# Cross-attention scores: one fp32 product of 32 rows in place of bf16 parts

**Trace summary.** The page is one execution under the profiler, slowest core; times in us unless marked ns, Lnnn a source line. Parts: engine busy times, 40 slices in busy tenths (PEclk is TensorE's granted clock), DMA queues, the critical chain, the costliest instruction groups (busy, mean ns, idle before and its releaser), DMA issues. The chain is left out here.

```text
span 620.6 us, 11015 instructions; the slowest of 8 cores (612.0 to 620.6 us)
## 1 busy us (share of the span) xinstructions
PE 471.1 (76%) x3768; PEld 285.8 (46%) x3768; DVE 355.0 (57%) x926; ACT 335.1 (54%) x964; POOL 153.7 (25%) x177
## 2 busy tenths in 40 slices
PE   4409737989889899889898896578966898655961
PEld 2304313565565565655556655434444443433320
DVE  3703237789888888887887885244243430652232
ACT  1402325787887888888888887321334024531230
POOL 3000004555455455364365353000000000000000
PEclk9999977899999999999999999756988558755685
DMA  7159310000050060042032000010001100010000
GB/s 187 53 175 312 138 32 19 16 19 4 10 193 10 10 194 10 2 140 71 2 115 95 2 26 12 0 35 17 1 9 43 51 1 1 20 50 33 0 1 8
DMA packets 13014, 32.82 MB, mean 53 GB/s; under 512 B 2272, under 2 KB 9056, under 8 KB 11488
## 3 DMA queue, kind: packets, MB, share of 16 engines
q1 hardware_dynamic: 12960, 32.13, 16.5%
HBM read 27.27 MB, written 1.70 MB: 47 GB/s over the span
## 5 line engine op out<-in xcount | busy, mean ns | idle before, releaser
L746 DVE TENSOR_REDUCE x_mrow<-banks 128x2 f32<-128x512 f32 x64 | 43.0, 689 | 70.7 <-PE banks L641 70.7
L731 ACT ACTIVATE scratch<-banks 128x512 f32<-128x512 f32 x48 | 28.7, 597 | 101.0 <-PE banks L672 101.0
L1379 ACT ACTIVATE scratch<-banks,l_mn 128x128 f32<-128x128 f32 x192 | 67.5, 370 | 0.3 <-DVE l_mn L1495 0.3
L1435 POOL TENSOR_TENSOR scratch<-scratch 128x512 f32<-128x512 f32 x48 | 60.9, 1270 | 17.7 <-DVE scratch L1467 17.7
L1226 PE MATMUL banks<-l_wa,l_y 128*128 128x512 f32 x96 | 52.3, 627 | 15.2 <-ACT scratch L1350 9.0
L1442 POOL TENSOR_TENSOR scratch<-scratch,l_rn 128x256 f32<-128x256 f32 x48 | 38.3, 797 | 92.4 <-DVE l_rn L1485 92.4
L666 PE MATMUL banks<-x_query_stack,x_key_stack 128*128 128x256 bf16 x128 | 40.7, 332 | 24.1 <-DMA x_query_stack<-x_query_parts_dram 24.1
L1447 POOL TENSOR_TENSOR scratch<-scratch,l_rs 128x256 f32<-128x256 f32 x48 | 40.2, 837 | 40.9 <-DVE l_rs L1501 40.9
L641 PE MATMUL banks<-x_keys_r,qmr 32*128 32x256 f32 x128 | 44.2, 478 | 6.1 <-ACT qmr L722 4.5
L672 PE MATMUL banks<-mt,cb 128*128 128x256 bf16 x128 | 40.9, 335 | 3.5 <-DVE mt L758 3.5
L641 PEld LDWEIGHTS banks<-x_keys_r,qmr 32*128 32x128 f32 x128 | 28.7, 295 | 30.7 <-issue 20.3
(11 more groups left out here) (215 smaller groups left out, 996.9 us busy)
## 6 DMA issues: line engine op xcount, KB each, us to landing
l_wa<-in_wa SPq DMA_DIRECT2D x6, 1536.0 KB, 10.4
l_wf<-in_wf SPq DMA_DIRECT2D x6, 580.5 KB, 9.2
l_wa<-in_wa SPq DMA_DIRECT2D x6, 512.0 KB, 11.4
w<-in_w SPq DMA_DIRECT2D x1, 2368.0 KB, 11.8
x_key_stack<-x_key_parts_dram SPq DMA_DIRECT2D x4, 576.0 KB
x_query_stack<-x_query_parts_dram SPq DMA_DIRECT2D x12, 192.0 KB
l_vm<-scratch SPq DMA_DIRECT2D x24, 96.0 KB, 2.1
cf<-in_cf SPq DMA_DIRECT2D x1, 771.0 KB, 8.3
```

The costliest lines, as they stand in the source:

```text
L746: dve.tensor_reduce(maxima.row[p][:, t, j, 2 * p:2 * p + 2], halves(ring_bank(f"R{r}")), AX.X, ALU.max).then_inc(ring_read.sem, 1)
L1379: ins = act.activation(t.pr[:, N % 2, x, :], r_bank[hh][:, c * P:(c + 1) * P], ACT.Exp, scale=-1.0, bias=t.mn[:, N % 2, x:x + 1], accum_ou ...
L1435: pool.tensor_tensor(qk, ta, tb, ALU.add).then_inc(rotated, 1)
```

**Starting point.**

- time, median of 3: 622.62 us (619.01 to 624.7)
- span of the profiled execution, core 1, the slowest: 620.6 us
- spans of the 8 cores in it: 612.0 to 620.6 us
- busy: TensorE, its weight loads: 471.1 us, 285.8 us
- busy: VectorE, ScalarE, GpSimd: 355.0, 335.1, 153.7 us

**Reference program.**

```python
x = x + g_xattn[l] * cross_attention_l(layernorm(x), ctx)     # l = 0..3, 16 heads of 8
x = x + g_ffn[l]   * ffn_l(layernorm(x))
# cross_attention_l:
q, k, v = y @ Wq, ctx @ Wk, ctx @ Wv          # layers 1 and 3 with biases
if l == 0: q, k = rope(rms_norm(q)), rope(rms_norm(k))
s = q @ k.T / sqrt(8)                         # per head, 256 x 256
# layer 1: a 256 x 256 mask on s; layer 2: a mask of padded keys
o = softmax(s) @ v @ Wo
```

**Modification.** The parts, the stacks, their DRAM tensors and DMAs, and the product that subtracts the maximum are removed. A head's 8 dimensions now lie on 16 rows, so that 16 heads fill two tensors of 128 rows (index p); four tiles of 32 rows hold two heads each. Row 8 of each head is a row of ones in the keys and takes the negated maximum in the queries; row 9 carries the key mask of layer 2. An S item is one fp32 product over 32 rows with 512 columns (two heads side by side, each with zeros in the other's rows). The query, key and rotary projections are done twice (p = 0, 1), the masked queries are made by ScalarE straight from PSUM, once in reduced fp32 and once in fp32, and T turns 512 columns instead of 256. The R, T, S and O items share six banks in TensorE's order. The first weight load grows from 6 to 10 blocks of 128 columns. In layer 2 the product that adds the pad mask to the R items is gone.

```diff
-W_FIRST = 6 * P
+W_FIRST = 10 * P
@@ KeysAndValues
-        pe.matmul(self.keys, g.wm(f"k{l}"), g.ctxT[:, :], start=True, stop=True).then_inc(self.keys_filled, 1)
+        for p in range(2):
+            mm = pe.matmul(self.keys[:, p, :], g.wm(f"k{l}_{p}"), g.ctxT[:, :], start=True, stop=True)
+        mm.then_inc(self.keys_filled, 1)
...
-        self.key_parts.vector(dve)
+        if l == 2:
+            dve.tensor_tensor(self.kv.kr[:, :, :], self.kv.k[:, :, :], g.padrow[:, :].unsqueeze(1).broadcast_to([P, 2, SEQ]), ALU.add)
+        else:
+            dve.tensor_copy(self.kv.kr[:, :, :], self.kv.k[:, :, :])
-class Stacking:
...
-class KeyParts:
...
@@ RopeProjections (all of its operations over [P, 2, SEQ])
+                dve.tensor_scalar(k, k, g.f("maxrow", 1), None, ALU.add).then_inc(self.keys_stored, 1)
+                dve.wait_ge(self.keys_stored, 2)
+                dve.tensor_copy(self.kv.kr[:, :, :], k).then_inc(self.keys_stored, 1)
-SCORE_BANKS, RING_BANKS = 3, 3
+RING_BANKS = 6
+BANKED = [name for name in CROSS_ORDER if name[0] in "RTSO"]
@@ cross_attention, rows
-                if l == 2:
-                    pe.matmul(halves(bank), g.b("selq", HEADS * P)[:, 4 * j * P:4 * j * P + P], g.padrow[:, :].unsqueeze(1).broadcast_to([P, 2, SEQ]),
-                              start=True, stop=False, skip_group_check=True)
                 for x in range(2):
-                    mm = pe.matmul(bank[:, x * SEQ:(x + 1) * SEQ], qmr[lanes, 2 * p + x, t * P:(t + 1) * P], kv.kr[lanes, :],
-                                   start=l not in (1, 2), stop=True, skip_group_check=True)
+                    mm = pe.matmul(bank[:, x * SEQ:(x + 1) * SEQ], qr[lanes, p, x, t * P:(t + 1) * P], kv.kr[lanes, p, :],
+                                   start=l != 1, stop=True, skip_group_check=True)
@@ turn_maxima
-                for t in range(TILES):
-                    mm = pe.transpose(bank[:, t * P:(t + 1) * P], maxima.row[p][:, t, :, :].rearrange("p j i -> p (j i)"),
-                                      g.f("ident"))
+                for x in range(2):
+                    for t in range(TILES):
+                        at = (x * TILES + t) * P
+                        mm = pe.transpose(bank[:, at:at + P], maxima.row[p][:, x, t, :], g.f("ident"))
@@ scores
-                if n == 0:
-                    pe.wait_ge(*stacking.done)
-                    pe.wait_ge(*kv.stacked)
-                    pe.wait_ge(g.cb_loaded, 16)
-                if n >= SCORE_BANKS:
-                    pe.wait_ge(*probs_ready.at(n - SCORE_BANKS + 1))
                 if l == 1:
-                    add_mask(st[:, n % SCORE_BANKS, :], g.mask2[1][:, kc, :])
-                for x in range(2):
-                    h, half = 4 * j + 2 * p + x, st[:, n % SCORE_BANKS, x * SEQ:(x + 1) * SEQ]
-                    pe.matmul(half, kv.stack[:, h, kc * P:(kc + 1) * P], kv.q_stack[:, h, :],
-                              start=l != 1, stop=False, skip_group_check=True)
...
-                    mm = pe.matmul(half, g.cb[:, sel:sel + P], mt[p][:, :], start=False, stop=True, skip_group_check=True)
-                mm.then_inc(scores_ready.sem, 1)
+                    add_mask(bank, g.mask2[1][:, kc, :])
+                pe.matmul(halves(bank), kv.k[lanes, p, kc * P:(kc + 1) * P], qs[p][lanes, :, :],
+                          start=l != 1, stop=True, skip_group_check=True).then_inc(scores_ready.sem, 1)
@@ sync
-            stacking.sync(sp, [s.key_parts.stacking for s in before])
-            if l == 0:
-                load_rest(g, sp)
+        if l == 0:
+            @block.sync
+            def _(sp):
+                load_rest(g, sp)
@@ scalar
-            for i in range(4):
-                ins = act.activation(qmr[:, i, :], q_all[:, :], ACT.Copy, scale=g.f("rowmask", 4)[:, i:i + 1])
+            for to, ready in ((qr, qr_masked), (qf, q_masked)):
+                for p in range(2):
+                    for x in range(2):
+                        mask(to, p, x, ready)
@@ vector
-                chain.link(dve.tensor_scalar(mlo[:, :], turned, -1.0, g.f("lomask", 1), ALU.mult, ALU.mult))
-                dve.scalar_tensor_tensor(out=mt[p][:, :], in0=turned, scalar=-1.0, in1=mlo[:, :],
-                                         op0=ALU.mult, op1=ALU.subtract).then_inc(ring_read.sem, 1)
+                dve.tensor_tensor(qs[p][:, :, :], halves(bank_of(f"T{p}")), qf[:, p, :, :], ALU.add).then_inc(ring_read.sem, 1)
```

More of the change, by code:

```diff
@@ L44 @@
 GELU = "gelu_and_others"
-W_NAMES = (["q0", "q0r", "k0", "k0r", "v0", "o0", "q1", "k1", "v1", "o1", "q2", "k2", "v2", "o2", "q3", "k3", "v3", "o3"]
+W_NAMES = ([f"{n}_{p}" for n in ("k0", "k0r", "q0", "q0r") for p in range(2)] + ["v0", "o0"]
+           + [n for l in (1, 2, 3) for n in (f"q{l}_0", f"q{l}_1", f"k{l}_0", f"k{l}_1", f"v{l}", f"o{l}")]
            + [f"m1_{e}" for e in range(EXPERTS)] + [f"m2_{e}" for e in range(EXPERTS)]
@@ L50 @@
 W_AT = {n: P * i for i, n in enumerate(W_NAMES)}
-W_FIRST = 6 * P
-V_NAMES = (["bq1", "bk1", "bv1", "bo1", "bq3", "bk3", "bv3", "bo3", "qn", "qnr", "kn", "knr", "gamma", "beta", "zero"]
+W_FIRST = 10 * P
+V_NAMES = ([f"bq{l}_{i}" for l in (1, 3) for i in range(4)] + [f"bk{l}_{p}" for l in (1, 2, 3) for p in range(2)]
+           + ["bv1", "bo1", "bv3", "bo3", "qn", "qnr", "kn", "knr", "gamma", "beta"]
            + [f"mb1_{e}" for e in range(EXPERTS)] + [f"mb2_{e}" for e in range(EXPERTS)]
@@ L80, in constants @@
     p = np.arange(P)
[L81 to L84, removed]
+    dim, at_max, at_pad = p % 16 < HD, p % 16 == HD, p % 16 == HD + 1
+    f["headmean"] = ((p[:, None] // 16 == p[None, :] // 16) & dim[:, None]) / HD
+    side = p[:, None] % 32 // 16 == np.arange(2)[None, :]
+    f["rowmask"] = (side & dim[:, None]) * 1.0
+    f["padone"] = (side & at_pad[:, None]) * 1.0
+    f["none"] = np.zeros((P, 2))
+    f["padval"] = at_pad[:, None] * MASKED
+    f["maxrow"] = at_max[:, None] * 1.0
+    f["keyscale"] = np.where(dim, HD ** -0.5, 1.0)[:, None]
     opad = np.zeros((P, 4, 32))
@@ L93, in constants @@
         ang = (t[None, :].astype(np.float32) * fr[d % (HD // 2)][:, None]).astype(np.float64)
+        scale = np.where(dim, scale, 0.0)[:, None]
         f[n + "cos"] = np.cos(ang) * scale
@@ L185, in __init__ @@
         self.mask2 = [sb(n, [P, TILES, SEQ], BF16) for n in ("mask2_q", "mask2_k")]
-        self.parts_dram = {side: nc.dram_tensor(f"x_{side}_parts_dram", (PARTS, HD, HEADS, SEQ), BF16, kind="Internal").ap() for side in ("query", "key")}
         self.scratch = sb("scratch", [P, 16, BANK], F32)
@@ L388, in vector @@
         dve.wait_ge(self.keys_filled, 1)
-        dve.tensor_scalar(self.kv.k[:, :], self.keys, g.vec(f"bk{l}" if l != 2 else "zero"), HD ** -0.5,
-                          ALU.add, ALU.mult).then_inc(self.keys_stored, 1)
+        for p in range(2):
+            ins = dve.tensor_scalar(self.kv.k[:, p, :], self.keys[:, p, :], g.vec(f"bk{l}_{p}"), g.f("keyscale", 1), ALU.add, ALU.mult)
+        ins.then_inc(self.keys_stored, 1)
         dve.wait_ge(self.keys_stored, 1)
-        self.key_parts.vector(dve)
+        if l == 2:
+            dve.tensor_tensor(self.kv.kr[:, :, :], self.kv.k[:, :, :], g.padrow[:, :].unsqueeze(1).broadcast_to([P, 2, SEQ]), ALU.add)
+        else:
+            dve.tensor_copy(self.kv.kr[:, :, :], self.kv.k[:, :, :])
         dve.wait_ge(self.values_filled, 1)
@@ L404, in __init__ @@
     def __init__(self, g):
-        self.k, self.kr = g.sb("x_keys", [P, SEQ], F32), g.sb("x_keys_r", [P, SEQ], F32R)
-        self.parts, self.rest = g.sb("x_key_parts", [P, PARTS, SEQ], BF16), g.sb("x_key_rest", [P, SEQ], F32)
-        self.stack, self.q_stack = g.sb("x_key_stack", [P, HEADS, SEQ], BF16), g.sb("x_query_stack", [P, HEADS, SEQ], BF16)
+        self.k, self.kr = g.sb("x_keys", [P, 2, SEQ], F32), g.sb("x_keys_r", [P, 2, SEQ], F32R)
         self.vpad = g.sb("x_vpad", [P, TILES, 4 * 160], F32)
@@ L491, in __init__ @@
             g.sem("rope_" + n) for n in ("filled", "squared", "mean_sq", "rstd", "rotated", "values_filled", "keys_stored"))
-        self.sq, self.rs, self.t1, self.t2 = (g.scratch[:, n, :].rearrange("p (i s) -> p i s", i=2) for n in range(8, 12))
+        self.sq, self.rs, self.t1, self.t2 = (g.scratch[:, n:n + 2, :].rearrange("p i (u s) -> p i u s", u=2) for n in range(8, 16, 2))
         self.sides = (("k", g.ctxT), ("q", g.y))
-        self.key_parts = KeyParts(g, kv)
-        self.plain, self.swapped, self.means = ([g.ps[:, 3 * i + bank, 0:SEQ] for i in range(2)] for bank in range(3))
+        self.plain, self.swapped, self.means = (
+            [g.ps[:, 3 * i + bank, :].rearrange("p (u s) -> p u s", u=2) for i in range(2)] for bank in range(3))
         self.values = g.ps[:, VALUES_BANK, 0:SEQ]
@@ L502, in tensor @@
         for i, (n, src) in enumerate(self.sides):
-            pe.matmul(self.plain[i], g.wm(n + "0"), src[:, :], start=True, stop=True)
```

(159 more changed lines are left out.)

53 lines of the change are left out of this document (18 added, 35 removed).

**After the run.** Change in run time: +10.3%.

The changed kernel takes 685.88 us (median of 4 runs, 683.95 to 690.58) against 623.66 us before: a ratio of 1.1025, 95% interval 1.0958 to 1.1093. It is slower by 62 us, where no more than 13 us were allowed for and a small gain was forecast. All eight cores agree (677.9 to 682.1 us in the profiled execution).

What follows compares the result with a forecast made beforehand. Cross attentions were held bound by TensorE's wait for the query stack, then its own stream. Terms -16 - 5 - 1 - 4 + 12 + 9 + 4 = -1 us, about -6 with an earlier fast clock; predicted 616 us, 602 to 636.

Steps and rivals of the forecast that it cites:

- the wait for the stacked queries: Layers 0 and 3: TensorE's initial wait for the query stack nearly disappears, saving 16 us and 5 us.
- the wider rotary work and the larger first load: Layer 0: these were counted as adding 4 us.
- the pad mask's products: Layer 2: dropping these products, 9.9 us busy in 16 pieces, was counted as saving 4 us.
- an fp32 product of 512 columns: Each score item: should hold TensorE about 1.7 us slow, 0.85 us fast; 0.8 and 0.4 us more than before.
- score products hide the row products before them: Layers 0, 2 and 3: different-row tiles run side by side, so each score item hides a 0.7 us row item.
- a denser stream raises the clock sooner: Each layer: fast clock comes some 1 to 2 us earlier, taking the sum from -1 to about -6 us.
- the later half of the scores: Layers 0, 2 and 3: only this half pays, between full-height value and ones items; 4 us a layer, 12 in all.
- layer 1 at 9 us: Layer 1: full-height mask products separate the tiles, so the fp32 score products add 9 us.
- the 1 us for small waits: Layers 1 and 2: hardly any wait for the queries to remove, perhaps 1 us saved together.
- leave the clock low longer: Cross attentions: 32-row fp32 products prolong the low clock, 10 us a layer, near 637 us; chance of slower 0.24.
- missing overlap: Cross attentions: 32-row fp32 products don't overlap their neighbours, 10 us a layer, near 637 us; chance of slower 0.24.

**Why the prediction was wrong.**

The main cause: with score products of 32 rows TensorE stayed at 1.2 GHz through the scores of all four layers but for their last 3 us, and under that clock an fp32 score product held it 2.0 us wherever nothing ran beside it. In layer 1's later part the granted clock fell from 1.00 to 0.50, and eight score items with their products by values and ones took 35 us instead of 15. Widening the score product to 128 rows and changing nothing else brought the clock back to 1.00 there and the whole from 685.9 to 640.7 us. Narrowing it to 32 rows in the kernel before, bf16 as it was, took 653.05 us against 623.65: layer 1 lost its fast clock on all eight cores and took 69.6 us instead of 50.4, and layer 3's later part ran at 0.50. The type matters at least as much: with the 32 rows kept and the product in reduced fp32 the kernel took 616.2 us, although the clock stayed low through most of every layer. The loss is of the two together, four-fold work under half the clock: either one taken away gives back most of the 62 us (45.2) or more than all of it (69.7).

Point by point:

- That the wait for the stacked queries goes: right. The first score product started at 31.82 instead of 45.01 us in layer 0, 13.2 us sooner; forecast were 16 less 4 for the wider rotary work and the larger first load. The turned maxima were in fact ready 2.8 us later there (31.68 against 28.89 us). In layer 3, counted from the layer's normalised input, the first score product started after 11.9 us instead of 16.7, 4.8 us sooner (5 forecast). In layer 2, where the pad mask's products went too, it started after 11.8 us instead of 16.5.
- That an fp32 product of 512 columns holds TensorE about 1.7 us at the low clock: right in kind and undersized, 2.0 us; at the fast clock 0.85 us was forecast and 0.95 to 1.05 us measured, with the product over 128 rows. The Trainium skill, page "FP8 and Floating Point Precision", section "TensorE Precision Notes", says that true fp32 takes four passes through the array. The trace agrees in kind: the same product took 0.72 us in reduced fp32 at the same clock, 2.8 times less.
- That score products hide the row products before them, since tiles of different rows run side by side: right, and undersized. Five of each took 5.7 us in layer 0 after, against 8.4 before, because score products of different tiles ran beside each other too. The Trainium skill, page "TensorEngine Tiling (Array Packing)", section "Key Properties", says that tiles work independently and in parallel; the trace agrees, since five products of 2.0 us alone would be 10 us.
- The step that failed is the clock. The prediction took it that a denser stream raises the clock sooner, priced the later half of the scores at 4 us a layer, near its fast rate of 0.4 us more an item, and layer 1 at 9 us. The stream was denser and the clock did not rise. In layer 3 the later part, from the first product that needs its turned maxima to the update of x, took 30.2 us instead of 14.1: 16 us more, not 4. Layer 1 took 38.6 us more, not 9: there a mask product over 128 rows stands before each score product, so nothing ran side by side, and the 33 us of scores that had run mostly at 2.4 GHz became 72 us at 1.2. By its own terms, without the 5 us for an earlier clock and the 1 us for small waits, the prediction had -8, +9, 0 and -1 us for layers 0 to 3; measured were +2.6, +38.6, +6.9 and +10.5.
- The trace of before held a row against that step. In layer 3 TensorE was busy all of the first 17 us of scores at a clock of 0.50, while row products over 32 rows stood between the score products, and had the fast clock in the next 9 us, when they were through:

```profile
566.00:583.00 17.00, 17.00 (x80) 8.17 (x80) 5.72 (x9) 4.61 (x8) 0.00 (x0) 0.50 0.00 1
583.00:592.00 9.00, 8.07 (x90) 3.29 (x82) 0.91 (x2) 3.60 (x7) 0.00 (x0) 0.96 0.01 2
```

- In layer 1 the two terms can be told apart: of 38.6 us, 32.1 came back with 128 rows (89.0 to 56.9 us). The other 6.5 us are, by an estimate, the four-fold work at the fast clock: an item took 0.95 us against four bf16 products at some 0.11 us (0.44 us), which is 0.5 us more, or 8 us for 16 items, somewhat more than is left.
- The prediction named "leave the clock low longer" as the way to a slower kernel, but as one alternative beside missing overlap, at 637 us. That was the right danger at a quarter of its size (14 us over before, and 62 came): it counted 10 us a layer, without its own 4 us for layer 0, and left out that everything else on TensorE slows with it. A group of value products went from 0.57 to 1.01 us, a mask product from 0.22 to 0.53.

The Trainium skill, page "TensorE: Matmul & The Clock Gate", section "What's actually happening", says that the default state is throttled and that activity releases it, by how busy TensorE has been lately. The traces show the two levels, 0.50 and 1.00, in these layers. They do not bear out reading "busy" from the profile's busy time: TensorE was busy 32.65 of 35 us at a clock of 0.50, and with 128 rows 15.98 of 19 us at 1.00.

What stays open: which of its properties makes a 32-row product leave the clock where it is, and whether 64 rows would do. Neither was tried. Nor is it shown how many such products a stream bears: in layer 1 of the kernel before the clock rose at 430 us with row products over 32 rows still in the stream, between mask products over 128, and with 32-row score products in reduced fp32 it rose on some cores for the last 8 us of a layer.

**What to carry to other kernels.**

Cutting a product from 128 rows to 32 costs no columns and lets tiles run side by side, but a whole stage can lose TensorE's fast clock by it; compare the granted clock of the stage, not only the length of one product, and price every product of that stage at both levels. Do this above all where full-height products stand between the narrow ones, so that the tiles cannot overlap: layer 1 paid 38.6 of 58.6 us. And count an fp32 product's four-fold work at the clock that the stage will have: the two prices do not simply add, as 128 rows gave back 45 us with the fp32 product and 20 us with the reduced one.

**What the runs showed of the hardware that was not expected.**

- Of kernels with the same fp32 columns, the one with 128 rows ran faster: 640.7 against 685.9 us.
- Products over 128 rows in the stream did not raise the clock by themselves. In the kernel with reduced fp32 score products of 32 rows, groups of value and ones products (128 rows, 32 columns of weights) of 1.01 us stand between score products of 0.72 us in layers 0, 2 and 3, and on the slowest core the granted clock of layer 3's later part (572 to 590 us) is 0.50, with TensorE busy 16.59 of 18 us.
- Score products of four different 32-row tiles ran at the same time: five of them, each 2.0 us alone, and five row products were through in 5.7 us.
